# Expert weights in three waited transfers, and the activation's low part first on VectorE: a layer of attention and 32 experts on one core

**Profile.** The page is one execution under the profiler, slowest core; times in us unless marked ns, Lnnn a source line. Parts: engine busy times, 40 slices in busy tenths (PEclk is TensorE's granted clock), DMA queues, the critical chain, the costliest instruction groups (busy, mean ns, idle before and its releaser), DMA issues. The chain is left out here.

```text
span 3747.0 us, 73872 instructions
## 1 busy us (share of the span) xinstructions
PE 3419.2 (91%) x20373; PEld 2915.2 (78%) x20375; DVE 2189.7 (58%) x4740; ACT 1623.2 (43%) x3672; POOL 1743.5 (47%) x2208
## 2 busy tenths in 40 slices
PE   6999999999999999999999999966998999999987
PEld 5888888888888788888888888864786777777766
DVE  6665665656656566566565665656663444444448
ACT  2543544435445354354543544532123444444443
POOL 2544435444344353443544435456223555555548
PEclk9999999999999999999999999987998999999999
DMA  2211103102112111110311102126324777767767
GB/s 84 63 33 37 54 21 120 55 27 63 27 50 93 48 62 35 38 52 24 102 63 36 54 24 62 46 80 229 126 67 133 169 184 157 176 164 170 176 153 271
DMA packets 231780, 339.91 MB, mean 91 GB/s; under 512 B 20304, under 2 KB 105552, under 8 KB 230640
## 3 DMA queue, kind: packets, MB, share of 16 engines
q1 hardware_dynamic: 198128, 244.43, 20.3%
q0 software_dynamic: 33280, 91.02, 11.6%
HBM read 225.00 MB, written 110.38 MB: 90 GB/s over the span
## 5 line engine op out<-in xcount | busy, mean ns | idle before, releaser
L588 DVE TENSOR_TENSOR ptl<-TP,pth 128x512 fp32r<-128x512 f32 (+1 forms) x640 | 407.3, 636 | 255.5 <-ACT pth L746 245.6
L746 ACT CAST pth<-TP 128x512 fp32r<-128x512 f32 (+1 forms) x640 | 347.2, 550 | 312.7 <-PE TP L923 309.8
L838 PE MATMUL O<-pth,vh 128*128 128x256 f32 (+1 forms) x1280 | 402.9, 315 | 26.8 <-DVE ptl L588 23.6
L576 DVE TENSOR_REDUCE negmax<-S 128x1 f32<-128x384 f32 (+7 forms) x512 | 379.3, 747 | 22.7 <-PE S L908 16.9
L838 PE MATMUL S<-kTh,qTh 128*128 128x512 f32 (+3 forms) x768 | 308.2, 401 | 67.2 <-ACT prob L738 29.3
L404 POOL TENSOR_TENSOR work<-work,cst 128x320 f32<-128x320 f32 x128 | 132.9, 1038 | 501.7 <-ACT work L730 501.7
L840 PE MATMUL O<-pth,vl 128*128 128x256 f32 (+1 forms) x1280 | 359.7, 281 | 0.0
L839 PE MATMUL O<-ptl,vh 128*128 128x256 f32 (+1 forms) x1280 | 359.5, 281 | 0.0
L838 PE MATMUL S<-wph,xTh 128*128 128x512 f32 (+1 forms) x1024 | 353.8, 346 | 3.5 <-issue 1.7
L1674 POOL DMA_INDIRECT acc_d<-yb,idy x144 | 229.4, 1593 | 255.7 <-ACT yb L1725 237.8
L839 PE MATMUL S<-wpl,xTh 128*128 128x512 f32 (+1 forms) x1024 | 346.3, 338 | 0.0
(11 more groups left out here) (320 smaller groups left out, 9433.3 us busy)
## 6 DMA issues: line engine op xcount, KB each, us to landing
raww<-in_L_ffn_w_dram SPq DMA_DIRECT2D x33, 1024.0 KB, 7.8
stage<-in_L_attn_w_aq_dram SPq DMA_DIRECT2D x68, 256.0 KB, 3.0
raww<-in_L_ffn_w_dram SPq DMA_DIRECT2D x33, 512.0 KB, 11.2
stage<-in_L_attn_w_ao_dram SPq DMA_DIRECT2D x64, 256.0 KB, 2.6
work<-in_L_attn_x_dram SPq DMA_DIRECT2D x64, 256.0 KB, 2.8
xt_d<-work SPq DMA_DIRECT2D x64, 256.0 KB, 2.8
a<-acc_d SPq DMA_DIRECT2D x64, 256.0 KB, 3.9
h_d<-work SPq DMA_DIRECT2D x40, 256.0 KB, 3.1
```

Of the source, the lines that this page charges most:

```text
L576: nc.vector.tensor_reduce(negmax[:, n % 4:n % 4 + 1], S[:, a, 0:(IB * ib + a + 1) * P], AX_X, ALU.max, negate=True).then_inc(max_ready, 1)
L588: nc.vector.tensor_tensor(ptl[:, n % 2, 0:w], TP[:, n % 2, 0:w], pth[:, n % 2, 0:w].bitcast(F32), ALU.subtract).then_inc(tp_lo, 1)
L746: nc.scalar.copy(pth[:, n % 2, 0:w], TP[:, n % 2, 0:w]).then_inc(tp_hi, 1)
L838: mm(out, ah, bh, start=first, stop=False)
```

**Timings so far.**

| | us |
|---|---|
| three runs | 3728.04, 3738.14, 3741.01 |
| their median | 3738.14 |
| the profiled execution | 3748.78 |
| its span, first to last instruction | 3747.0 |
| PE busy in the span | 3419.2 (91%) |
| DVE, ACT, POOL busy | 2189.7, 1623.2, 1743.5 |
| 142 rounds of `experts`, from the first `down` to the last but one | 777.10 |

**Task.**

```python
T = flat.shape[0]                                  # 4096 tokens, 512 features
scores = jax.nn.softmax(flat @ router_w.T, axis=-1)
topk_w, topk_ids = lax.top_k(scores, 4)
topk_w = topk_w / jnp.sum(topk_w, axis=-1, keepdims=True)
ids = topk_ids.reshape(-1)
sort_idx = jnp.argsort(ids)
xs = jnp.take(flat, sort_idx // 4, axis=0)         # rows in the order of their experts
gu = lax.ragged_dot(xs, w1, group_sizes)           # w1: 32 x 512 x 512
g, u = jnp.split(gu, 2, axis=-1)
act = jax.nn.silu(g) * u
ys = lax.ragged_dot(act, w2, group_sizes)          # w2: 32 x 256 x 512
# each token's four rows of ys are summed with the weights topk_w
```

**Patch.** Two things change in `experts`.

First, SP loads an expert's weights in thirds of 512 KB each: two halves of w1, then w2. It waits for each third to land before it issues the next one, and for the third one before it issues the tile of `x2`. The counts on `raw_in` become 48 per expert. ACT waits for the one third that it is about to split, and no longer for all.

Second, DVE makes `lo_act` ahead of `gate_of`, `next_rows` and `lo_h` in every round. The wait for `hh_done` stands behind it now.

```diff
@@ experts, sync
+            def load_third(e, r):
+                s, n = e % 2, (e + 2) % E
+                src = w2[n] if r == 2 else w1[n, r * 2 * P:(r + 1) * 2 * P]
+                sp.dma_start(raww[:, s, r * QC:(r + 1) * QC].rearrange("p (c f) -> p c f", c=2), src.rearrange("(c p) f -> p c f", p=P)).then_inc(raw_in[s], 16)
+                return 48 * (e // 2 + 1) + 16 * (r + 1)
+
             for e in range(E - 1):
                 sp.wait_ge(wl_ready, e * 3 + 3)
-                load_expert(sp, raww, e % 2, w1[(e + 2) % E], w2[(e + 2) % E], raw_in[e % 2])
+                for r in range(3):
+                    landed = load_third(e, r)
+                    sp.wait_ge(raw_in[e % 2], landed)
                 if e < X2N:
                     sp.dma_start(x2[:, e], x2_t[e]).then_inc(x2_in, 16)
...
@@ experts, scalar
                         with act.If(r < 3):
-                            wait_apart(act, raw_in[1 - s], j * 32 + 32 * (s + 1))
+                            wait_apart(act, raw_in[1 - s], j * 48 + r * 16 + (48 * s + 16))
...
                         with act.If(n < m + 1):
                             wait_apart(act, dn_done, t0 + 1)
+                            wait_apart(act, raw_in[1 - s], j * 48 + (48 * s + 16 * m + 16))
...
@@ experts, vector
                         wait_apart(v, act_ready, t + 1)
+                        lo_act(t - 1)
                         v.wait_ge(hh_done, t + 2)
                         gate_of(*at)
                         next_rows(t + 1, at[1])
                         lo_h(t + 1, half(t + 1))
-                        lo_act(t - 1)
                         with v.If(r < 3):
```

More of the change, by code:

```diff
@@ L1660, in _ @@
                 sp.dma_start(hs[:, i], h_t[NS + i, :, 0:M]).then_inc(hs_in, 16)
-            sp.wait_ge(raw_in[0], 32 * (E // 2 + 1))
+            sp.wait_ge(raw_in[0], 48 * (E // 2 + 1))
         @block.gpsimd
@@ L1727, in _ @@
             for s in range(2):
-                act.sem_inc(raw_in[s], 32)
+                act.sem_inc(raw_in[s], 48)
             act.sem_inc(wh_ready, 3)
```

**Effect.** Change in run time: -1.2%.

The changed kernel took 3688.74 us, the median of four runs from 3686.78 to 3691.28. The kernel before took 3739.57 us beside it, four runs from 3728.04 to 3742.91. The ratio is 0.9877, with an interval of 0.9863 to 0.9891, so the change is faster by 41 to 51 us. The forecast was 3706, faster, with a range of 3686 to 3734. The sign and the range held; the gain was put too low.

What follows compares the result with a forecast made beforehand. PE's waits in `experts`, for gathered rows and for `aTl`, were taken to lose most of about 90 us. Rows -48.7 + 15, clock -8, expert changes +13.5, DVE's order -4 made -32: 3738 to 3706 us, range 3686 to 3734.

Steps and rivals of the forecast that it cites:

- Where time is lost: In `experts`, about 90 us lost where PE waits, mainly for gathered rows beside weight loads and for `aTl` at expert changes.
- A third's landing and SP's waits: In SP's weight loads, a first third lands in 5.5 us, and SP's waits between thirds cost nothing.
- Waits for rows: PE's waits for gathered rows in `experts`: 48.7 us go, 15 remain, 0.5 us for each of 30 loads.
- pauses suffice: Rival: gathers beside a first third land within their 5.6 us, so the remaining 15 us go too; 3691 us, chance 0.21.
- The rival of alternation: Weights and gathers share DMA engines alike whatever is queued, so thirds only spread the delays; 3734 us, chance 0.15.
- The clock: PE's granted clock in `experts` averages 0.99, lowered nearly all behind long waits for rows; 8 us to be gained.
- The changes of expert: At 30 expert changes, waits for `aTl` hidden by waits for rows come out: 33 us against 19.5, so 13.5 appear.
- DVE's order: Making `aTl` first on DVE gains 0.13 us at each of 30 expert changes, 4 us in all.
- handover from `aTl` to `down`: DVE to waiting PE takes 0.26 us; 0.60 less 0.26, with `ac` 0.11 to 0.28 later, leaves 0.06 to 0.23 us.
- The chain behind `aTl`: On DVE, the chain behind `aTl`, ending in `ac`, runs 0.11 to 0.28 us later than before.
- The falsifiers: Signs: `aTl` waits shrink, `ac` waits appear at expert changes, not ordinary rounds; gathers start about 0.8 us behind `hTl`.
- The sum: On the profiled execution of 3748.78 us, all terms together give -32 us, so 3717 there.

Runs made afterwards that it cites:

- x2_first: The changed kernel with the tile of `x2` moved ahead of the three thirds and waited for by itself; 3688.63 us, ratio 0.9878.
- thirds_only: The changed kernel with DVE's order put back to that of the kernel before, the waited thirds kept; 3700.43 us, ratio 0.9903.

**Why the prediction was right, and where it was too small.**

**Where time is lost: right.** PE waits in `experts` for rows and at the changes of expert. Both went down, and nothing outside the stage moved by more than 3 us.

**A third's landing and SP's waits: right.** I took 5.5 us for a first third; the next issue, which waits for it, comes after 5.82 (median). The first third was to be issued 0.4 us behind the gather and is, by 0.36. SP's waits cost nothing: late `gate_up`, where a missing weight would show, is 2.9 us against 2.7.

**Waits for rows: the mechanism right, the rest too large.** I left 15 us; 8.4 are there by starts (5.5 + 8 x 0.17 = 6.9 by the rows on PE). I had the gather beside a first third landing 0.5 us late, 30 times. The trace has 0.9 us for it, and `x2_first`, which shortens that meeting, changes 1.2 us. So the gather comes through a first third within its slack: what I called "pauses suffice". What I put at nothing, the gathers that meet a second or third one, costs 6.0. The time of "pauses suffice", 3691, is the nearest of my cases to the 3688.74, but in part by luck: it takes 15 us more from the rows than the forecast, and they gave 8; the rest came from the changes of expert. The landing of 6.5 us that was to show it could not be read, as the trace after has no landings of gathers in the stage.

**The rival of alternation: wrong.** The Trainium skill, "DMA: Bandwidth & Descriptors", section "Queues, rings and completion order", has each engine alternate between the queues with work, packet by packet. Its packet is a whole run of descriptors, typically 9 to 17; how the profile's packets relate to that no run here shows, so its rule stays open. What I made of it, that the queues share the engines alike whatever is queued, is refuted: `thirds_only` is at 3700 and not at 3739, and the waits for rows return as soon as the pauses go (26.5 us against 5.5). I counted in the traces the data packets (2 KB or more) that start in each us behind a load's first issue, as a mean over the 26 loads that a tile of `x2` follows. The rows of weights are all of q1, that tile among them:

| us behind the issue | 3 | 4 | 5 | 6 | 7 | 8 |
|---|---|---|---|---|---|---|
| before, weights | 94 | 132 | 135 | 136 | 158 | 64 |
| before, scatter and gather | 26 | 16 | 7 | 3 | 14 | 64 |
| after, weights | 84 | 72 | 10 | 11 | 47 | 127 |
| after, scatter and gather | 39 | 34 | 70 | 40 | 29 | 14 |

Before, the tail of the gather trickles as long as weights are queued, and the scatter, which stands behind it on q0, has its first packet only 7.5 us behind the load's issue, though POOL issued it at 2.3 (medians). After, POOL issues it at 2.1 and it begins at 4.3; the first third is over by 5, and most of the scatter passes in the pause.

**The clock: right.** I put 8 us on it. The six stretches at the lower clock behind long waits are gone, and PE's busy time fell by 8.5 us. (Busy time isn't the clock alone: in `thirds_only`, with one such stretch, it is 701.72.)

**The changes of expert: the step that failed.** I had the waits there grow by 13.5 us (from 19.5 to 33), and 4 come back through DVE's order: 9.5 us more than before. By starts they fell from 23.7 us (`down` and `ac` together) to 19.5, 4.2 less. That is 13.7 us of the error. `thirds_only` splits it. Without the order, late `down` is 36.3 us, and the waits for `aTl` with 0.17 on each are 27.6 + 30 x 0.17 = 32.7, so the 33 was right. It is the order's gain that was too small. Beside the thirds it takes 36.3 to 19.5, which is 16.8, and gives 5.3 back in later rows (3.1 to 8.4), for the gathers are issued later, 0.48 us in the change shown (I had 0.5). The net 11.5 is the difference of the two stages, 734.57 less 723.24 = 11.33. I had 4, with the cost to the rows in the 15 above.

The place of the error is one line. I took the handover from `aTl` to `down`, 0.26 us, for that from `ac` to its transposes too: "0.60 less 0.26 leaves 0.06 to 0.23". But the transposes start 0.05 us behind `ac` (2989.54 to 2989.59). The chain behind `aTl` moved by 0.10 in the change shown, where `gcol` and `idx` start 0.07 us apart, and by 0.23 or a little more in about half of the 27 changes with a late `hTh`; I had 0.11 to 0.28, so that term held. In the change shown 0.60 - 0.05 - 0.10 = 0.45 us are won (4.30 to 3.85 in the table of times from `hTh`). On the mean over such changes the transposes start 3.94 us behind `hTh`, against 4.33 in `thirds_only`, and 30 x 0.39 = 12, not 4. The rest of the 16.8 isn't taken apart.

**The falsifiers.** Waits for `aTl` shrank, and waits for `ac` appeared: 17 of the 18 places in the stage where the trace books one follow a late `hTh` by 3.8 to 4.0 us, so all but one are changes of expert and not ordinary rounds. Gathers start 0.80 us behind `hTl` (2988.01 to 2988.81), as I had it.

**The sum.** On the profiled execution I had -32; the stage gave -53.9. Rows gave 8 us more than forecast (-41.7 by starts, not -33.7) and the changes of expert 13.7 more. The runs gave 41 to 51, since the profile of before lies above its median.

**What to carry to other kernels.**

Where a bulk load that isn't urgent makes gathers late, as here, try it in pieces, each waited for before the next, with pieces short enough that a gather issued beside one still lands within its slack. Read that slack from the timeline (use less issue, less median landing) and test the piece's size against it: here 512 KB nearly passed (8 us stay of 50) and 1 MB did not. When a wait is traded for another along a chain, take each handover from its own pair of instructions; a neighbour's was wrong by 0.2 us, thirty times. Look at what the engine still has to do between the wait and its first instruction.

**What the runs showed of the hardware that I had not expected.**

- A waiting PE starts at different distances from DVE's end: 0.25 or 0.26 us behind `aTl` in all 30 waits of the two traces, 0.05 or 0.06 behind `ac` in all 27. The trace shows what lies between. Behind `aTl`, PE's sequencer runs a wait (0.04 to 0.09 us behind DVE's end) and register work of line 1040 (0.14 to 0.20) before the first weight load, in all 30; `down` takes its weights from a place that is computed at run time. Behind `ac` nothing stands between, and the transposes have fixed places. No run moves that register work ahead of the wait.
- Queued weights nearly stop the other queue: 3 packets of gather and scatter against 136 of weights in the us that begins 6 us behind a load's issue, and a scatter issued at 2.3 us has its first packet at 7.5 (4.3 with the pauses).
- Three transfers in a row cost less than two of the same sum (0.9948 against 0.9973), and six no less than three. This stays open.
- Where ACT starts late with no releaser shown, moving its table reads together changed how it was spread (longest 1.5 to 2.1 us), not the sum (37.2 us).
